# Input of a two-way scan laid out in pairs of blocks, and loaded in larger transfers

### Which function is being tuned?

```python
x = x + conv_scan(groupnorm(x))          # x: (N 4, C 512, H 32, W 48), float32

def groupnorm(v, G=32, eps=1e-5):        # over 16 channels x H x W, no affine part
    ...
def conv_scan(f):                        # along W, forward and then backward
    def step(prev, x_i):
        y = einsum('oc,nch->noh', Wc, prev) + b       # Wc: 512 x 512
        y = where(y >= 0, y, prelu_a * y)
        return y + x_i
    # forward over w = 0..47, then the same step backward over the result
```

### What was edited?

x lies in DRAM as (tile, partition, sample, W, H) instead of (tile, sample, partition, W, H), so that consecutive samples of a tile are consecutive for each partition. Blocks 0 to 11 are loaded in six transfers of two blocks each; both blocks of a pair wait on one semaphore. Block 12 and the pieces of 13 to 15 are loaded as before, from the new layout.

```diff
+LOADS = [(k, n, n + 2) for k in range(3) for n in (0, 2)] + [(3, 0, 1)]
...
-    KT, N, _, W, H = x.shape
+    KT, _, N, W, H = x.shape
...
-        x_loaded = [[sem(f"x_loaded{b}_{i}") for i in range(len(pieces(b)))] for b in range(NBLK)]
+        whole_loaded = [sem(f"whole_loaded{i}") for i in range(len(LOADS))]
+        x_loaded = [[whole_loaded[i]] for i, (k, n0, n1) in enumerate(LOADS) for n in range(n0, n1)]
+        x_loaded += [[sem(f"x_loaded{b}_{i}") for i in range(len(pieces(b)))] for b in range(len(x_loaded), NBLK)]
...
-            for b in range(NBLK):
+            for i, (k, n0, n1) in enumerate(LOADS):
+                sp.dma_start(xin[:, k, n0:n1, :, :], x[k, :, n0:n1, :, :]).then_inc(whole_loaded[i], 16)
+            for b in range(sum(n1 - n0 for _, n0, n1 in LOADS), NBLK):
                 w0 = 0
                 for i, size in enumerate(pieces(b)):
                     sp.dma_start(xin[:, b // N, b % N, w0:w0 + size, :],
-                                 x[b // N, b % N, :, w0:w0 + size, :]).then_inc(x_loaded[b][i], 16)
+                                 x[b // N, :, b % N, w0:w0 + size, :]).then_inc(x_loaded[b][i], 16)
...
-        "in_x": x.reshape(N, KT, P, H, W).transpose(1, 0, 2, 4, 3),
+        "in_x": x.reshape(N, KT, P, H, W).transpose(1, 2, 0, 4, 3),
```

### What did one profiled run look like?

How to read it: one execution, slowest core, us unless ns; L and a number is a source line. 1 busy time by engine, 2 the same in 40 slices (tenths; PEclk the granted TensorE clock), 3 DMA queues, 4 the chain that set the end, 5 groups by cost and what they waited for, 6 DMA issues and landing times.

```text
span 377.5 us, 10144 instructions
## 1 busy us (share of the span) xinstructions
PE 354.2 (94%) x3116; PEld 352.3 (93%) x3116; DVE 285.4 (76%) x920; ACT 226.6 (60%) x798; POOL 24.0 (6%) x36
## 2 busy tenths in 40 slices
PE   0269999999999999999999999999999999999996
PEld 0169999999999999999999999999999999999996
DVE  2677888888878888656656778778787787787786
ACT  4754465565665665655655656656656556566564
POOL 2178200000000000000000000000000000000002
PEclk9999999999999999999999999999999999999999
DMA  7998000000000000000000112212212112122123
GB/s 304 421 414 306 3 0 0 1 0 0 1 0 0 0 1 0 0 0 0 0 0 0 58 56 83 83 56 83 82 57 83 71 68 83 60 79 83 56 83 111
DMA packets 10665, 26.30 MB, mean 70 GB/s; under 512 B 1313, under 2 KB 1569, under 8 KB 10657
## 3 DMA queue, kind: packets, MB, share of 16 engines
q1 hardware_dynamic: 10512, 26.22, 17.9%
q10 hardware_dynamic: 144, 0.00, 0.0%
HBM read 13.63 MB, written 12.58 MB: 69 GB/s over the span
## 4 chain that ended last, share of the span: by engine, by line
PE 90%; DMA 4%; POOL 2%; SPq 1%; ACT 1%; issue 1%; DVE 1%; ACTq 0%; DVEq 0%; POOLq 0%
PE psum L294 88%; DMA xin<-in_x 4%; PE psum L254 1%; SPq L206 1%; PE psum L264 1%; POOL state L518 1%; POOL state L515 1%; POOL rstd L508 0%; PE psum L247 0%; ACT state L315 0%; DVE state L382 0%; ACT above L352 0%; DVE state L430 0%; ACT state L318 0%; ACT dev L325 0%
## 5 line engine op out<-in xcount | busy, mean ns | idle before, releaser
L294 PE MATMUL psum<-state,w_t 128*128 (+1 forms) x2976 | 332.8, 275 | 0.0
L294 PEld LDWEIGHTS psum<-state,w_t 128*128 128x128 f32 x2976 | 332.5, 192 | 0.3 <-DVE state L430 0.2
L352 ACT ACTIVATE above<-psum,params 128x128 f32<-128x128 f32 x376 | 139.7, 372 | 132.4 <-PE psum L294 129.2
L425 DVE TENSOR_TENSOR state<-above,state 128x128 f32 (+1 forms) x376 | 109.4, 291 | 69.5 <-ACT above L352 58.4
L354 ACT ACTIVATE below<-psum,negative 128x128 f32<-128x128 f32 x376 | 139.8, 372 | 0.0
L430 DVE SCALAR_TENSOR_TENSOR state<-below,negative,state 128x128 f32 (+1 forms) x376 | 123.5, 349 | 6.7
L468 DVE TENSOR_TENSOR state<-state,xin (+1 forms) x47 | 32.1, 684 | 0.0
L364 DVE BATCH_NORM_STATS2 bstat<-xin 128x6 f32<-128x512 f32 x34 | 21.5, 674 | 11.9 <-DMA xin<-in_x 11.9
L382 DVE TENSOR_SCALAR state<-xin,mean,rstd 128x320 f32<-128x320 f32 (+1 forms) x68 | 26.7, 438 | 0.3 <-POOL rstd L508 0.3
L538 POOL TENSOR_TENSOR state<-state,xin 128x128 f32<-128x128 f32 x4 | 2.3, 573 | 330.0 <-DVE state L430 330.0
L236 PE MATMUL psum<-chan,same_group 128*128 128x128 f32 (+1 forms) x8 | 2.3, 381 | 17.8 <-DVE chan L378 17.8
(11 more groups left out here) (31 smaller groups left out, 27.4 us busy)
## 6 DMA issues: line engine op xcount, KB each, us to landing
out_y<-state SPq DMA_DIRECT2D x47, 256.0 KB, 2.0
xin<-in_x SPq DMA_DIRECT2D x13, 768.0 KB, 12.6
xin<-in_x SPq DMA_DIRECT2D x5, 256.0 KB, 18.3
xin<-in_x SPq DMA_DIRECT2D x2, 512.0 KB, 19.4
w_t<-in_w SPq DMA_DIRECT2D x4, 256.0 KB, 11.2
out_y<-state SPq DMA_DIRECT2D x1, 192.0 KB, 1.9
out_y<-state SPq DMA_DIRECT2D x1, 64.0 KB, 1.6
params<-in_par ACTq DMA_DIRECT2D x1, 2.5 KB, 4.9
```

The costliest lines, as they stand in the source:

```text
L294: mm = nc.tensor.matmul(psum[:, 4 * par + o, 0:COLS], w_t[:, k, o * P:(o + 1) * P], xs[k], start=k == 0, stop=k == 3)
L352: nc.scalar.activation(above[:, par, o, :], z, ACT.Relu, bias=params[:, o:o + 1], scale=1.0).then_inc(above_done, 1)
L425: nc.vector.tensor_tensor(sts[o], above[:, par, o, :], sts[o], ALU.add).then_inc(part_done, 1)
```

### How fast was the old version?

| | before |
|---|---|
| time, median of 3 runs | 378.8 us (378.78 to 379.49) |
| the profiled execution: its time, its span | 379.27 us, 377.5 us |
| granted TensorE clock, mean (1 is full) | 0.998 |
| busy: TensorE, VectorE, ScalarE, GpSimd | 94%, 76%, 60%, 6% of the span |
| chain that ended last | TensorE 90%, DMA 4%, GpSimd 2% |
| loads of x: transfers, size | 13 of 768 KB, 5 of 256 KB, 2 of 512 KB |

### Faster or slower?

Change in run time: +0.53%.

| | before | after |
|---|---|---|
| time, median (range) of 6 runs each | 379.22 us (378.78 to 379.89) | 381.33 us (380.47 to 381.59) |
| ratio, 95% interval | | 1.0053 (1.0042 to 1.0065), +2.0 us (1.6 to 2.5) |
| the profiled execution: its time, its span | 379.27 us, 377.5 us | 381.51 us, 379.6 us |

The account below looks back on a forecast made before the run. The head, the first 39 us, paced by landings of x and in-order queues, was taken to bound the change: 1.82 less 0.35, about 1.5 us, on 378.8 gives near 380.3 us, range 379.4 to 381.2.

Parts of the forecast that it names:

- The wait for the partner: ScalarE's start on block 8: waits for block 9's landing, so 22.5 instead of 20.69 us, 1.82 us later.
- nothing later gives the delay back: After the head: TensorE is full from there on, so about 1.5 us stays in the kernel's time.
- VectorE's backlog: VectorE's statistics from block 12, begun at 28.34 us: start roughly 0.8 us later, less than the chain's shift, so hidden.
- the 0.35 us that faster rows were to give back: Loads of x: 12 KB rows at some 427 GB/s, 2% faster, bring the pair 8 and 9 forward 0.3 to 0.4 us.
- the filler matmuls: TensorE, in the head's chain of waits before the group means of tile 2: 5.46 us, with no slack to give back.

### Why was the prediction right in direction and too low in size?

**The main cause, shown.** Loading two blocks in one transfer makes the first wait for the second. ScalarE, which needs block 8, started on it at 22.54 us, when the pair was there, in place of 20.69 us. Behind block 8's statistics in its queue stood the group values of channel tile 1, on which filler matmuls, the group means of tile 2 and GpSimd's normalising wait in turn; GpSimd's last scales came 2.00 us later, and the time rose by 2.0 us (1.6 to 2.5). Two runs show it: with blocks 8 and 9 as the only pair the kernel took 382.0 us, and with those two alone loaded one by one 380.2, against 381.3 for the change and 379.1 to 379.5 for the kernel before. A third shows the way that the delay takes: with all pairs kept, but the group values moved ahead of block 8 on ScalarE, it took 379.8 us. Part of that gain, at most 1.0 us by estimate, may be the order's own, as the order was not tried without pairs. The Trainium skill, in "DMA: Bandwidth & Descriptors", section "Why a DMA increments its semaphore by 16 and not by 1", states that only the full count of 16 means that all data have landed. By that, the trace agrees: both engines that read the pair wait for the count of 16, and VectorE began its run over both blocks at 22.48 us, ScalarE its part of block 8 at 22.54.

**The wait for the partner, priced at 1.82 us, up to the landing of block 9: right.** The pair landed within 0.03 us of where block 9 had landed alone, 22.48 against 22.51 us.

**The forecast that nothing later gives the delay back: right.** The chain reached the scan 2.0 us later, and the span grew by 2.0 us.

**VectorE's backlog, forecast to hide behind the chain: right.** Its run of statistics from block 12 began 0.61 us later (28.95 against 28.34), forecast as 0.8, and it then idled 1.51 us waiting for ScalarE.

**The step that failed: the 0.35 us that faster rows were to give back.** By the sum, 1.82 less 0.35, ScalarE was to start on block 8 some 1.47 us later; it started 1.85 us later. The pair 8-9 landed at 22.48 us where block 9 had landed at 22.51: 0.03 us was given back. The rate was as forecast. In the trace a row of 6 KB took 234 ns on a DMA engine and one of 12 KB 460 ns (medians), 8 ns less than two short ones, and the pairs 6-7 and 8-9 landed 3.68 us apart in place of 3.76: 427 GB/s in place of 418. The Trainium skill, "DMA: Bandwidth & Descriptors", section "Where 436 GB/s comes from", puts the ceiling of the ports into SBUF at 435 GB/s; both rates lie below that. The same section says that for transfers between HBM, the chip's DRAM, and SBUF the HBM side binds, at about 358 GB/s. Here, with one core at work, both rates exceeded that, and the measurement decides.

What the sum left out is the start: the first two blocks landed at 7.82 us in place of 7.46, and that 0.36 us ate the gain of the four pairs that follow. The new layout makes the start late, and not the length of the rows, as far as one trace of each kernel shows: in the new layout the second block landed at 7.86, 7.97 and 8.15 us in three kernels that load single blocks of 6 KB rows first, and at 7.67, 7.82 and 7.84 in three that load pairs of 12 KB rows first; in the old layout it landed at 7.46 with single blocks and at 7.43 with pairs. The forecast moved the rate of a steady stretch onto a stretch that begins cold, and priced the new row stride at nothing.

**A smaller term that was taken as fixed: the filler matmuls.** The 32 passes took 5.60 us in place of 5.46, and from 4.81 to 5.82 us in the traces of this case whose chain runs through them, because TensorE's clock rises in their midst. Two windows of the kernel before (stretch, length, busy time by engine, PEclk, DMA share, GB/s) show it in the count of matmul passes:

```profile
26.00:28.00 2.00, 2.00 (x11) 2.00 (x11) 1.72 (x3) 0.82 (x2) 1.92 (x3) 1.00 0.99 391
28.00:30.00 2.00, 2.00 (x20) 2.00 (x19) 2.00 (x6) 0.00 (x0) 1.90 (x2) 1.00 1.04 414
```

The fillers start 213 ns apart at first and 112 ns apart afterwards, which fits the two levels of the clock, 1.2 and 2.4 GHz. PEclk reads 1.00 in both stretches, but the trace's record of the granted clock begins, at full clock, within 0.06 us of the step in every kernel: at 28.00 us before the change and at 30.14 after it. Until then TensorE had run a few group matmuls and, since 23.96 and 25.81 us, fillers back to back. Over the eight traces 13 to 23 of the starts were the slow 213 ns apart, and each costs 0.10 us. What sets the moment was not tested, so the 0.14 us can't be put down to the change.

**The size.** Forecast +1.5 us, measured +2.0. On the chain, 0.38 us of the difference is ScalarE's later start (1.85 in place of 1.47) and 0.14 us the fillers. Of the miss in absolute time, 381.33 against 380.3 us, another 0.4 us lies in the base: three runs of the kernel before had a median of 378.8 us, six had 379.22.

**How much is whose.** The layout alone cost 0.2 us, a ratio of 1.0004 (0.9996 to 1.0013), which can't be told from none. Pairing alone, in the old layout, cost 1.4 us, 1.0036 (1.0022 to 1.0051). Both together cost 2.0 us, 1.0053 (1.0042 to 1.0065). Whether layout and pairing together cost more than pairing alone is not settled, as these intervals overlap.

### What carries over to other kernels?

Before transfers are merged, look for the consumer that starts on the first part: where a chain is paced by landings, merging delays that part by the time of the rest (here 1.85 us), and that has to be weighed against what the merged transfers gain in rate (here 2%, from 418 to 427 GB/s). Then look at what stands behind that consumer in its engine's queue: moving the one operation that others wait for ahead of it brought 1.5 of the 2.0 us with the larger transfers kept, part of it perhaps by the order alone. A gain in rate has to be summed from the first byte, not from a steady stretch.

### What did the runs show of the hardware?

The first packets of a load are slow, and more so where the rows lie apart. The first sixteen packets of x (about one on each DMA engine) took 484 ns on average in the kernel before and 503 ns with pairs in the old layout, both with 6 KB rows next to each other in DRAM, where 234 ns is the steady time. With the same rows 24 KB apart, in three kernels that load block 0 alone from the new layout, they took 729 to 812 ns. The 12 KB rows of the new layout took 985 to 1,126 ns in three kernels that load blocks 0 and 1 as a pair, against 460 steady. The steady spacing of 6 KB blocks was the same in both layouts, 3.76 and 3.77 us for two. So the stride shows at the start alone here, where the second block landed 0.4 to 0.7 us later with 6 KB rows; what in the memory does it stays open.

The same 32 filler matmuls took from 4.8 to 5.8 us, depending on when TensorE's clock rose: their starts were 213 ns apart until then and 112 ns afterwards. That made a difference of up to 1.0 us between the traced executions of these kernels.
